# Three elementwise steps of attention: from GpSimd to VectorE, in a graph-attention and expert kernel

## The diff under test

The low part of V, both halves of `residual` and both halves of `add` leave GpSimd's order and are put into VectorE's, with the same operands. Half of a residual stands after the later of its two scaled sums, the low part of V after V's first part and ahead of nb2, and each addition some operations after its division. The semaphore x1_ready is dropped, and its waits go to att_steps, which now counts six steps per graph.

```diff
             def body(at):
-                L, M, R, Q, Z = at(2), at(0), at(-1), at(-2), at(-3)
-                if Q:
-                    add(Q, 1)
+                L, Q, Z = at(2), at(-2), at(-3)
                 if Q:
...
                     rstd("rstd2", mv2, rs2, Q, S["ln2"], XSCALE)
-                if M:
-                    hold(pool, S["v_steps"], M.n * X_STEPS + X_STEPS, S["pool_turns"])
-                    hold(pool, S["o_ready"], (M.n - 1) * NT, S["pool_turns"])
-                    pool.tensor_tensor(V[:, M.p, 1].rearrange("p t h v -> p (t h v)"),
-                                       V[:, M.p, 0].rearrange("p t h v -> p (t h v)"),
-                                       Vhi[:, M.p, 0].rearrange("p t h v -> p (t h v)"), ALU.subtract) \
-                        .then_inc(S["rest_ready"], 1)
                 if Z:
-                    scatter(Z, [0, 1])
-                if R:
-                    residual(R, 0)
-                if Z:
-                    scatter(Z, [2])
-                if R:
-                    add(R, 0)
+                    scatter(Z, [0, 1, 2])
...
                 if Z:
                     scatter(Z, [3])
-                if R:
-                    residual(R, 1)
...
+            def residual(R, half):
+
+                ts = slice(2 * half, 2 * half + 2)
+                dve.wait_ge(S["t_steps"], R.n * NT + 2 * half + 2)
+                dve.tensor_tensor(T[:, ts, :, 0, :], T[:, ts, :, 0, :], T[:, ts, :, 1, :], ALU.subtract) \
+                   .then_inc(S["sum_ready"], 1)
...
+            def add(R, half):
+
+                dve.wait_ge(S["att_steps"], R.n * ATT_STEPS + 3 * half + 2)
+                xh = xr[:, bass.ds(R.n * NT + 2 * half, 2), :]
+                dve.tensor_tensor(xh, xh, att[:, 2 * half:2 * half + 2, :], ALU.add) \
+                   .then_inc(S["att_steps"], 1)
...
+                if Q:
+                    add(Q, 1)
                 if M:
                     edges(M)
...
+                if M:
+                    vc.wait()
+                    ge(dve, S["o_ready"], (M.n - 1) * NT)
+                    dve.tensor_tensor(V[:, M.p, 1].rearrange("p t h v -> p (t h v)"),
+                                      V[:, M.p, 0].rearrange("p t h v -> p (t h v)"),
+                                      Vhi[:, M.p, 0].rearrange("p t h v -> p (t h v)"), ALU.subtract) \
+                       .then_inc(S["rest_ready"], 1)
                 if Q:
                     shift(nb2, mv2, rs2, S["rstd2"], S["nb2_ready"], S["xn2_ready"], Q)
...
                     rt.did(dve.tensor_reduce(m01[:, 0, :], g8[:, :, :], AX.X, ALU.max))
+                if R:
+                    residual(R, 0)
...
                     mask(M, 2)
+                if R:
+                    add(R, 0)
...
                 if R:
                     scaled_sums(R, 3)
+                    residual(R, 1)
```

More of the change, by code:

```diff
@@ L135 @@
 RELUS = H * NT
-LN_STEPS, S_STEPS, MX_STEPS, ARG_STEPS, X_STEPS, ATT_STEPS, RT_STEPS = 8, 5, 2, 6, 2, 4, 24
+LN_STEPS, S_STEPS, MX_STEPS, ARG_STEPS, X_STEPS, ATT_STEPS, RT_STEPS = 8, 5, 2, 6, 2, 6, 24
 RT_SEL, RT_DM = 13, 14
@@ L284, in build @@
             adjn_ready z_ready z_used g_ready
-            o_ready t_steps sum_ready att_steps x1_ready
+            o_ready t_steps sum_ready att_steps
             ln2 rstd2 nb2_ready xn2_ready x2T_ready xn2T_ready gate_ready rt_steps ed_ready rank_ready
@@ L729, in scaled_sums @@
                                   f, ALU.mult).then_inc(S["t_steps"], 1)
+            def residual(R, half):
[3 more added lines that the diff above has]
+                   .then_inc(S["sum_ready"], 1)
             def attention(R, half):
                 c = Chain(dve, S["att_steps"], ATT_STEPS, R.n)
-                c.k = 2 * half
+                c.k = 3 * half
                 ts = slice(2 * half, 2 * half + 2)
                 dve.wait_ge(S["sum_ready"], R.n * 2 + half + 1)
-                ge(dve, S["x1_ready"], R.n * 2)
+                ge(dve, S["att_steps"], c.now())
                 c.did(dve.reciprocal(rec[:, ts, :], T[:, ts, :, 0, HD]))
@@ L789, in body @@
                 if Q:
-                    dve.wait_ge(S["x1_ready"], Q.n * 2 + 2)
+                    hold(dve, S["att_steps"], Q.n * ATT_STEPS + 6, S["dve_turns"])
                     stats2(Q, [2, 3])
@@ L914, in body @@
                 if R:
-                    dve.wait_ge(S["x1_ready"], R.n * 2 + 1)
+                    hold(dve, S["att_steps"], R.n * ATT_STEPS + 3, S["dve_turns"])
                     if Q:
-                        dve.wait_ge(S["nb2_ready"], Q.n + 1)
+                        hold(dve, S["nb2_ready"], Q.n + 1, S["dve_turns"])
                     stats2(R, [0, 1])
```

## What the kernel has to compute

```python
def _L0_gnn_ref(x, adj, W, a):
    h = (x @ W).reshape(Bq, Nq, H, HD).transpose(0, 2, 1, 3)
    a1, a2 = (a[:, :HD], a[:, HD:])
    s1 = jnp.einsum('bhnd,hd->bhn', h, a1)
    s2 = jnp.einsum('bhmd,hd->bhm', h, a2)
    e = jax.nn.leaky_relu(s1[:, :, :, None] + s2[:, :, None, :], NEG_SLOPE)
    e = jnp.where(adj[:, None, :, :] == 0, -jnp.inf, e)
    attention = jax.nn.softmax(e, axis=-1)
    out = jnp.einsum('bhnm,bhmd->bhnd', attention, h)
    return out.transpose(0, 2, 1, 3).reshape(Bq, Nq, H * HD)

def _L0_ffn_ref(x, Wg, bg, W1, b1, W2, b2):
    gate_scores = jnp.einsum('bsd,ed->bse', x, Wg) + bg
    topk_scores, topk_idx = jax.lax.top_k(gate_scores, K)
    topk_probs = jax.nn.softmax(topk_scores, axis=-1)
    combine = jnp.sum(topk_probs[..., None] * jax.nn.one_hot(topk_idx, E, dtype=x.dtype), axis=-2)
    for e in range(E):
        h = jax.nn.relu(jnp.einsum('bsd,hd->bsh', x, W1[e]) + b1[e])
        y = jnp.einsum('bsh,dh->bsd', h, W2[e]) + b2[e]
        out = out + combine[..., e:e + 1] * y
    return out
x = x + _L0_gnn_ref(_layernorm(x, axis=-1), adj, L0_gnn_W, L0_gnn_a)
x = x + _L0_ffn_ref(_layernorm(x, axis=-1), L0_ffn_Wg, L0_ffn_bg, L0_ffn_W1, L0_ffn_b1, L0_ffn_W2, L0_ffn_b2)
```

## Where the time went without the edit

| | before |
|---|---|
| median of 3 runs | 854.53 us |
| profiled execution, its span | 857.4 us, 855.4 us |
| VectorE, GpSimd busy, whole span | 70%, 54% |
| VectorE busy, 300 to 400 us | 78.95 us |
| GpSimd, TensorE, ScalarE busy there | 69.29, 74.79, 57.03 us |
| L709, once per graph | 16 times, from 61.3 to 451.3 us |
| TensorE's granted clock, 60 to 450 us | 0.75 of 2.4 GHz |
| L703 at 257.45 us (nb of the first normalisation) | 0.16 us |

### Profiler output for the unedited kernel

One profiled execution on the slowest core, in us unless ns is written; L12 is line 12 of the kernel. 1 busy time (PEld: TensorE's weight loads), 2 busy tenths in 40 slices (PEclk: granted clock), 3 DMA queues, 4 the chain that ended last, 5 costly groups with the idle time before them and its releaser, 6 DMA issues.

```text
span 855.4 us, 25186 instructions
## 1 busy us (share of the span) xinstructions
PE 561.6 (66%) x7570; PEld 490.6 (57%) x7571; DVE 600.2 (70%) x1645; ACT 453.2 (53%) x917; POOL 459.1 (54%) x436
## 2 busy tenths in 40 slices
PE   0647777767767677767876612888888888888200
PEld 0426767656667566666765612777776767777100
DVE  3737877878777877778778552767767777767465
ACT  0527465644655456544655112667666766766233
POOL 0012437666776667666777762456656555656300
PEclk9956886878787777868778755999999999999755
DMA  7702102221021111221000015222222222222487
GB/s 257 287 4 92 56 3 69 76 65 60 31 68 68 65 27 66 71 65 65 26 27 21 30 52 89 64 66 74 68 64 74 71 60 74 72 63 59 117 244 229
DMA packets 70460, 67.06 MB, mean 78 GB/s; under 512 B 7378, under 2 KB 54141, under 8 KB 70416
## 3 DMA queue, kind: packets, MB, share of 16 engines
q1 hardware_dynamic: 52064, 44.31, 17.5%
q0 software_dynamic: 8816, 17.46, 6.2%
q10 hardware_dynamic: 9536, 4.73, 2.0%
HBM read 44.16 MB, written 23.22 MB: 79 GB/s over the span
## 4 chain that ended last, share of the span: by engine, by line
DVE 27%; PE 23%; issue 20%; ACT 10%; POOL 9%; DMA 7%; SPq 2%; DVEq 1%; ACTq 1%; POOLq 0%
PE bank L1213 6%; DVE G L975 5%; ACT G L593 5%; PE bank L1204 4%; POOL rs L426 4%; DVE G L973 3%; DVE nb L703 3%; DVE bs L694 3%; POOL expert_rows L435 3%; DMA adji<-expert_out 3%; ACT xn L530 3%; PE bank L1066 2%; PE bank L1075 2%; DMA G<-in_L_ffn_W 2%; PE bank L1097 2%
## 5 line engine op out<-in xcount | busy, mean ns | idle before, releaser
L499 POOL DMA_INDIRECT expert_out<-ysb,bidx x142 | 158.7, 1118 | 122.2 <-DVE ysb L994 68.8
L435 POOL DMA_INDIRECT expert_rows<-rowt,idx x128 | 142.7, 1114 | 49.9 <-issue 49.3
L593 ACT ACTIVATE G<-bank,b1s,sc 128x256 f32<-128x256 f32 x284 | 137.3, 564 | 48.8 <-PE bank L1204 48.1
L525 ACT ACTIVATE G<-bank,s2c 128x512 bf16<-128x512 f32 x256 | 155.7, 673 | 1.8 <-PE bank L1052 1.8
L1075 PE MATMUL bank<-V,G 128*128 128x66 bf16 x3072 | 151.2, 211 | 3.4 <-DVE G L717 2.4
L1075 PEld LDWEIGHTS bank<-V,G 128*128 128x128 bf16 x3072 | 141.2, 110 | 8.7 <-DVE G L717 5.3
L530 ACT ACTIVATE xn<-xr,nb,rs 128x128 f32 (+1 forms) x128 | 52.7, 482 | 162.6 <-DVE nb L703 162.6
L1204 PE MATMUL bank<-xt,W1h 128*128 128x256 f16 x852 | 106.6, 275 | 29.8 <-issue 17.1
L1213 PE MATMUL bank<-W2h,G 128*128 x1704 | 106.6, 219 | 16.3 <-DVE G L975 16.3
L1213 PEld LDWEIGHTS bank<-W2h,G 128*128 128x128 f16 x1704 | 98.4, 98 | 26.4 <-issue 25.3
L717 DVE TENSOR_TENSOR G<-G,adjn 128x2048 bf16<-128x2048 bf16 x64 | 81.3, 1270 | 38.7 <-ACT G L525 38.6
(11 more groups left out here) (167 smaller groups left out, 900.6 us busy)
## 6 DMA issues: line engine op xcount, KB each, us to landing
adji<-in_adj SPq DMA_DIRECT2D x16, 1024.0 KB, 5.2
xb<-expert_rows SPq DMA_DIRECT2D x71, 130.0 KB, 2.3
adji<-expert_out SPq DMA_DIRECT2D x32, 256.0 KB, 4.2
out<-adji ACTq DMA_DIRECT2D x16, 256.0 KB, 3.1
expert_out<-ysb,bidx POOLq DMA_INDIRECT x142, 2.6
G<-in_L_ffn_W SPq DMA_DIRECT2D x1, 2048.0 KB, 15.6
expert_rows<-rowt,idx POOLq DMA_INDIRECT x128
xr<-in_x SPq DMA_DIRECT2D x1, 768.0 KB, 11.6
```

The source lines that it names most:

```text
L435: pool.indirect_dma_start(xs, bass.IndirectOffsetOnAxis(ap=idx[:, Z.p, k, j:j + 1], axis=0), rowt[:, Z.p, j, :], None).then_inc(scattered[ ...
L499: pool.indirect_dma_start(ybuf, bass.IndirectOffsetOnAxis(ap=bidx[:, B.q, t:t + 1], axis=0), ysb[:, B.q, t, :], None, bounds_check=2 * TOK ...
L525: act.activation(G[:, M.p, h, mt, :], zb[h][:, :], ACT.Relu, bias=s2c[:, M.p, mt, h:h + 1]).then_inc(S["z_used"], 1)
L593: act.activation(h32[:, U.p, c, :], Up[U.p][c // 2][:, (c % 2) * BLK:(c % 2 + 1) * BLK], ACT.Relu, bias=b1s[:, bass.ds(ex * NC + c, 1)], s ...
```

## Timing with the edit

Run time went up by 1.3%.

The kernel after took 868.51 us (median of 10 runs, 865.39 to 870.49), the kernel before 856.28 us in the same comparison (10 runs). The ratio is 1.013, with a 95% interval of 1.0107 to 1.0154: 12 us slower. The span of the profiled execution is 865.3 us, against 855.4.

What follows compares the result with a forecast made beforehand. VectorE was taken to set the attention stage's pace: 2.7 to 2.9 us added against 3.3 to 3.5 returned, net about 0.6 us per batch, 10 us over some 16 batches, giving 845 us (range 835 to 855).

Steps and rivals of the forecast that it cites:

- VectorE's time is on the path: Attention stage: VectorE is busy nearly 80% of each 26.0 us batch, and ScalarE and TensorE wait for it.
- The move adds 2.7 to 2.9 us of VectorE work per graph: Low part of V about 1.2 us, two subtractions and two additions 0.35 to 0.4 us each, plus waits on own results.
- 3.3 to 3.5 us of stretched instructions come back: VectorE instructions beside GpSimd operations shorten: nb by 1.75 us, L787 0.4, L880 0.5, L763 0.6, others 0.2.
- Nothing else in VectorE's program matters: Unwritten assumption: the sum for VectorE held only durations and waits, with no term of any size for added loop instructions.
- The named way to the slower side: Small stretches persist beside GpSimd's scatters and rs; 1.75 us returns against 2.8 added, about 870 us; slower by over 1%: 0.11.

## Looking back

### Why the prediction was wrong

The forecast was 845 us, about 10 us less than the kernel before, with a range of 835 to 855. The kernel took 868.51 us, 12 us more. Two things that the forecast left out came in: a stop of VectorE for its own code, which made the loss, and a new collision with GpSimd, which ate the gain. The main cause of the loss is that VectorE's loop, grown from 297 to 326 instructions by the moved work, ended at a place in its program where the jump back finds the loop's first instructions no longer at hand. VectorE then stands still for 2.8 us while they are fetched, at four jumps, 11.1 us in all. With 90 empty instructions (increments of a semaphore that nobody reads) put far ahead of the loop, and nothing else changed, the kernel took 855.35 us, the time of the kernel before. With 70 such instructions ahead of its unchanged loop, the kernel before took 870.77 us in place of 856.15.

Step by step:

- **VectorE's time is on the path: right.** In the kernel after with the 90 empty instructions, GpSimd's subtraction for the low part of the rows that go to the experts was cut to 2 of 128 values. That took 1.27 us per graph off four VectorE instructions that it had stretched (2.30 to 1.03 us), while VectorE's waits for GpSimd and for TensorE between 60 and 440 us changed by less than 0.5 us, and the kernel fell from 855.35 to 835.79 us.
- **The move adds 2.7 to 2.9 us of VectorE work per graph: right.** The five operations take 2.66 us. The sum had no term for the rest of VectorE's work, which grew by about 0.3 us per graph as well; why was not looked into.
- **3.3 to 3.5 us of stretched instructions come back: right for nb (L703), L787 and L763, wrong for L880.** nb went from 1.92 to 0.16 us, and these three and a small copy together from 3.73 to 0.44 us per graph. L880, the comparison for OH, was put down for 0.5 us. It had met GpSimd's addition; with that gone, it or the product of the division meets GpSimd's next large operation, the subtraction for the low part of the rows, and lasts about 1.8 us. The product of the division (L740), this comparison, the one before it, and g2 (L894, the scores without the best expert) together went from 1.66 to 2.45 us per graph instead of down. The forecast took the stretches off one by one and did not ask where the operation that stays on GpSimd would now run. With the five moved operations gone from GpSimd's order, that subtraction runs while VectorE reaches an instruction that reads two tensors, and no longer, as in the kernel before, mostly beside statistics. With the subtraction cut to almost nothing, the kernel after with its 90 empty instructions took 835.79 us, and the kernel before with the same cut 857.12 us. So the move by itself, without the fetch and without this collision, is worth 21.3 us, twice the forecast of 10. The collision takes about 20 of them, and the fetch another 13 (868.51 less 855.35 us).
- **Nothing else in VectorE's program matters: wrong, and it was not written down.** This step is behind 13 of the 23.5 us by which the forecast missed. The sum had durations and waits only. That VectorE's code is a loop, and that the diff adds instructions ahead of it and inside it, had no term. The profile before could not show the stop, since that kernel does not have it; its 19 packets on the instruction queue, four of them in the loop's first pass and none in the four repeats, became 38.
- **The named way to the slower side had nearly the right time, 870 us, for another reason.** It had the small stretches persist beside GpSimd's remaining work, with only the 1.75 us of nb returned. One of them did grow, but the others went, and without the fetch the kernel is as fast as the one before. That the time came near was luck.

On the fetch, the Trainium skill, page "Runtime: NRT & Kernel Launch", section "Instruction fetch mechanics", says that the sequencer streams code in blocks and that a taken branch to a target outside the resident window waits for it. The trace agrees, with 2.8 us for each such jump. The page gives blocks of 16 KiB, or 256 instructions. The packets measured here are of 8 KB, at places about 128 instructions apart, and the measurement decides.

On the stretches, the Trainium skill, page "GPSIMD Engine Reference", section "8. Key points", says that GpSimd shares its SBUF interfaces with VectorE and contends with VectorE instructions in a two-port mode or with two SBUF inputs. The traces agree: the product, the comparison and g2, which have two such inputs, ended 0.3 us after GpSimd's subtraction or within 0.1 us of it (they took 1.79, 1.83 and 1.03 us in place of 0.43, 0.19 and 0.17), while VectorE's aggregation of the statistics, with one input, took its usual 0.25 us for two beside it.

Two things stay open. The exact rule by which code is dropped is inferred from five positions of the loop and the places of the packets. And holding the subtraction back until the statistics start, on top of the 90 empty instructions, gave 848.89 us only: it still met g2, the one instruction with two inputs among them, which lasted 1.03 us in most graphs. A place for the subtraction that meets no such instruction was not tried.

### What to carry to other kernels

When work moves to an engine whose program is a loop, count its instructions too: look for a stop marked "issue" at the first instruction of the loop and for packets of the instruction queue inside it, and try the same loop some dozens of instructions further on before judging the change itself. When work leaves an engine whose operations stretch another's, as GpSimd's did here, follow the operations that stay: they run at other moments, and what they now run beside decides whether the gain is kept. A small instruction that lasts ten times its usual length and ends with the other engine's operation is the mark of it.

### What the runs showed of the hardware that was not expected

- A jump back over 297 instructions stopped VectorE for 2.8 us, or not at all, by its place in the program alone (870.77 against 856.15 us for the kernel), and a body of 333 instructions at the old place did not stop it (855.77 us).
- A GpSimd subtraction of 1.15 to 1.18 us cost nothing where it ran mostly beside VectorE's statistics (857.12 us with it nearly left out, 856.55 with it whole), and 20 us over 16 graphs where it met instructions with two inputs (835.79 against 855.35 us), although each of those takes no more than 0.2 to 0.43 us when alone.
- GpSimd may be held up by VectorE too: in the attention stage of the kernel after, its issue of an indirect store takes 0.96 to 1.06 us where no VectorE instruction over 0.7 us runs beside it, and took up to 2.4 us beside VectorE's large operations with two inputs (1.87 us in the row shown above). No run tested this.
